# A four-layer graph network: a per-slot wait of GpSimd and later turning of the sums in layer one, a bf16 relation product in layer two

**Profile.** How to read it: one execution, slowest core, us unless ns; L and a number is a source line. 1 busy time by engine, 2 the same in 40 slices (tenths; PEclk the granted TensorE clock), 3 DMA queues, 4 the chain that set the end, 5 groups by cost and what they waited for, 6 DMA issues and landing times. The chain is left out here.

```text
span 9289.8 us, 92434 instructions
## 1 busy us (share of the span) xinstructions
PE 5822.2 (63%) x29451; PEld 4852.4 (52%) x29451; DVE 4944.9 (53%) x10674; ACT 1772.7 (19%) x2700; POOL 6131.0 (66%) x6479
## 2 busy tenths in 40 slices
PE   4555555553477777777566666666435888888884
PEld 3444444442466666666355555555423555555553
DVE  6666666666422222222477777777644555555554
ACT  0000000002100000000300000000013555555553
POOL 5777777770377777777277777777403777777772
PEclk6666666665555555555677777777656888788886
DMA  5443444430222222222255555555302222222221
GB/s 177 110 115 110 115 113 112 115 103 2 50 63 63 63 63 62 63 63 63 85 165 164 165 165 164 164 165 165 88 1 53 74 72 74 72 74 73 74 72 36
DMA packets 388319, 880.26 MB, mean 95 GB/s; under 512 B 134341, under 2 KB 202872, under 8 KB 368224
## 3 DMA queue, kind: packets, MB, share of 16 engines
q0 software_dynamic: 232704, 538.22, 22.5%
q1 hardware_dynamic: 150242, 325.11, 10.6%
q10 hardware_dynamic: 4896, 11.01, 0.3%
HBM read 841.41 MB, written 32.45 MB: 94 GB/s over the span
## 5 line engine op out<-in xcount | busy, mean ns | idle before, releaser
L2097 POOL DMA_INDIRECT TMP<-schnet_table,src_idx x1616 | 1539.7, 953 | 962.2 <-issue 491.9
L1611 POOL DMA_INDIRECT PM<-hgt_kv_table,src_idx x1616 | 1527.7, 945 | 640.8 <-issue 466.0
L639 POOL DMA_INDIRECT PM<-gat_table,src_idx x1616 | 1532.8, 949 | 543.6 <-issue 490.4
L1169 POOL DMA_INDIRECT PM<-gcn_table,src_idx x1004 | 951.0, 947 | 306.0 <-issue 306.0
L1169 POOL DMA_INDIRECT TMP<-gcn_table,src_idx x612 | 577.4, 943 | 550.5 <-POOLq L1032 364.3
L1244 DVE TENSOR_TENSOR AC<-AC,ps 128x128 f32 x101 | 29.1, 289 | 1517.3 <-PE ps L1197 1517.3
L2124 PE MATMUL ps<-PM 128*128 128x128 f32 x3232 | 553.3, 325 | 351.6 <-issue 191.8
L1197 PE MATMUL ps<-TMP,PM 128*128 128x128 f32 x2008 | 480.1, 423 | 438.3 <-DMA PM<-gcn_table,src_idx 438.3
L1185 PEld LDWEIGHTS ps<-rows,xT 16*128 16x128 f32 x3232 | 691.7, 325 | 41.9 <-issue 22.0
L1185 PE MATMUL ps<-rows,xT 16*128 16x8 f32 x3232 | 701.3, 355 | 17.9 <-DVE xT L1231 17.9
L2169 DVE TENSOR_TENSOR PM<-ps,TMP 128x512 f32<-128x512 f32 x404 | 279.4, 692 | 802.1 <-issue 611.3
(11 more groups left out here) (379 smaller groups left out, 9606.2 us busy)
## 6 DMA issues: line engine op xcount, KB each, us to landing
PM<-local_dst_row SPq DMA_DIRECT2D x101, 1024.0 KB
PM<-local_dst_row SPq DMA_DIRECT2D x202, 512.0 KB, 3.9
PM<-in_attrT SPq DMA_DIRECT2D x101, 400.0 KB
PM<-gat_table,src_idx POOLq DMA_INDIRECT x1616
PM<-hgt_kv_table,src_idx POOLq DMA_INDIRECT x1616, 3.0
TMP<-schnet_table,src_idx POOLq DMA_INDIRECT x1616, 2.5
PM<-gcn_table,src_idx POOLq DMA_INDIRECT x1004, 2.5
xT<-in_rel_row SPq DMA_DIRECT2D x101, 128.0 KB, 2.8
```

What stands on the lines that cost most here:

```text
L639: pool.indirect_dma_start(out=g[:, par, t, 0:TAB0], out_offset=None, in_=tab0_d, in_offset=bass.IndirectOffsetOnAxis(ap=src_idx[:, i * ROU ...
L1169: pool.indirect_dma_start(out=g[n % DEEP][:, k, :], out_offset=None, in_=tab1_d, in_offset=bass.IndirectOffsetOnAxis(ap=src_idx[:, n * KT ...
L1611: pool.indirect_dma_start(out=g[:, par, t, 0:2 * P], out_offset=None, in_=kv_d, in_offset=bass.IndirectOffsetOnAxis(ap=src_idx[:, i * ROUN ...
L2097: pool.indirect_dma_start(out=g[:, b, k, :], out_offset=None, in_=tab3_d, in_offset=bass.IndirectOffsetOnAxis(ap=src_idx[:, (i * SLOTS + b ...
```

**Starting point.**

| | before |
|---|---|
| median time | 9291.27 us |
| time of the profiled execution | 9291.85 us |
| span in its profile | 9289.8 us |
| POOL (GpSimd) busy | 6131.0 us (66%), 6479 instructions |
| PE (TensorE matmul) busy | 5822.2 us (63%) |
| DVE (VectorE) busy | 4944.9 us (53%) |
| ACT (ScalarE) busy | 1772.7 us (19%) |
| mean granted TensorE clock | 0.678 of full speed |
| first layer's gathers | 54.7 to 2078.8 us |
| second layer's gathers | 2444.0 to 4463.6 us |

**Reference program.**

```python
# layer 0: attention over the edges that enter a node (4 heads of 32)
h = (x @ W).reshape(n, HEADS, C)
e = leaky_relu(a_s[src] + a_d[dst], 0.2)
m = segment_max(e, dst);  p = exp(e - m[dst]);  z = segment_sum(p, dst)
alpha = p / (z[dst] + 1e-16)
out = segment_sum(h[src] * alpha[:, :, None], dst)
# layer 1: graph convolution
out = segment_sum((dinv[src] * dinv[dst])[:, None] * h[src], dst) + bg
# layer 2 needs, for each edge and each of 8 heads:
attn = attn * rel_scale[edge_rel] / sqrt(16)       # rel_scale is 16 x 8
```

**Patch.** In the first layer GpSimd, having issued a slot's four gathers, waits until all four have landed. The sums of a round go into one PSUM bank by parity, are copied out once, and are turned and added in the next round. The copy and the transpose of the source scores (`alpha`) for the next round are issued ahead of the end of a round. In the second layer the scaled relation table is split into three bf16 pieces stacked on 48 partitions, the one-hot of the edge types is bf16 on the same 48 partitions with two buffers, and the edge types have one buffer in place of two. Cut to its core:

```diff
@@ first layer, GpSimd
                             pool.indirect_dma_start(out=g[:, par, t, 0:TAB0], ...).then_inc(g_ready[par][b], 16)
+                        pool.wait_ge(g_ready[par][b], 16 * KT * (j + 1))
@@ first layer, TensorE
-                    def turn(i, h):
-                        pe.wait_ge(node_copied, 2 * i + h + 1)
-                        pe.wait_ge(acc_step, 3 * i + 7 + h)
-                        nc.tensor.transpose(PS[0][:, h, 0:P], by_node[:, h, 0:P], ident[:, :])
-                        nc.tensor.transpose(PS[0][0:Z0, h, P:2 * P], by_node[:, h, P:GW], ident[:, :]).then_inc(turned, 1)
+                    def turn(i, par):
+                        pe.wait_ge(node_copied, i + 1)
+                        pe.wait_ge(acc_step, 2 * i + 6)
+                        nc.tensor.transpose(PS[0][:, par, 0:P], by_node[:, par, 0:P], ident[:, :])
+                        nc.tensor.transpose(PS[0][0:Z0, par, P:2 * P], by_node[:, par, P:GW], ident[:, :]).then_inc(turned, 1)
+
+                    def scores_t(i):
+                        pe.wait_ge(alpha_kept, i + 1)
+                        pe.wait_ge(seg, seg_base(i))
+                        met(pe, i)
+                        nc.tensor.transpose(raw, alpha[:, :, :].rearrange(flat_q), ident[:, :]).then_inc(raw_t, 1)
...
-                                m = nc.tensor.matmul(PS[1][:, bank, 0:GW], o, row_, start=start, stop=stop)
+                                m = nc.tensor.matmul(PS[1][:, par, 0:GW], o, row_, start=b + k == 0, stop=b + k == SLOTS + KT - 2)
...
                         if not last:
                             dst_scores(i + 1, 0)
+                        if narrow and i > 0:
+                            turn(i - 1, 1 - par)
...
                             sums(i, b, par)
-                            if narrow and b == 2:
-                                turn(i, 0)
-                        if narrow:
-                            turn(i, 1)
+                            if b == 1 and not last:
+                                scores_t(i + 1)
+                        if narrow and last:
+                            turn(i, par)
@@ first layer, ScalarE
+                        if not last:
+                            keep_alpha(j + par, i + 1, 1 - par)
                         if narrow:
-                            for h in range(2):
-                                act.wait_ge(agg, i * SLOTS + 2 * h + 2 + AHEAD)
-                                nc.scalar.copy(by_node[:, h, :], PS[1][:, h, 0:GW]).then_inc(node_copied, 1)
+                            if i >= 2:
+                                act.wait_ge(turned, i - 1)
+                            act.wait_ge(agg, i * SLOTS + SLOTS + AHEAD)
+                            nc.scalar.copy(by_node[:, par, :], PS[1][:, par, 0:GW]).then_inc(node_copied, 1)
@@ first layer, VectorE (add_half twice a round becomes add_round, called in the next round after between(i, 1))
+                    def add_round(i, par):
+                        at = acc2[:, :, bass.ds(first_node(dve, i * ROUND), P)]
+                        dve.wait_ge(turned, i + 1)
+                        dve.wait_ge(acc_step, 2 * i + 8)
                         for d in range(2):
-                            dve.scalar_tensor_tensor(at[:, d, :], at[:, d, :], scale2[:, d:d + 1], PS[0][:, 0, d * P:(d + 1) * P], ALU.mult, ALU.add).then_inc(acc_step, 1)
+                            dve.scalar_tensor_tensor(at[:, d, :], at[:, d, :], scale2[:, d:d + 1], PS[0][:, par, d * P:(d + 1) * P], ALU.mult, ALU.add).then_inc(acc_step, 1)
@@ second layer
-        types = A.take(RW, parts=2 * 32, dtype=I32)
-        oh16 = A.take(RW, parts=2 * 32)
+        KINDS = PIECES * NREL
+        types = A.take(RW, parts=KINDS, dtype=I32)
+        oh16 = A.take(2, RW, parts=KINDS, dtype=BF16)
+        rel, relf, relb = A.take(H2, parts=KINDS), A.take(H2, parts=KINDS), A.take(H2, parts=KINDS, dtype=BF16)
...
-                            m = nc.tensor.matmul(rel_ps[par][:, t, :], oh16[kind_rows(par), t * P:(t + 1) * P], rel_rows[kind_rows(par), :], start=True, stop=True)
+                            m = nc.tensor.matmul(rel_ps[par][:, t, :], oh16[:, par, t * P:(t + 1) * P], relb, start=True, stop=True)
...
-                    dve.tensor_tensor(oh16[kind_rows(par), :], types[kind_rows(par), :], rel_iota[kind_rows(par), :].to_broadcast([NREL, RW]), ALU.is_equal).then_inc(ty_done, 1)
+                def edge_types(i, par):
+                    dve.wait_ge(ty_ready, 16 * (i + 1))
+                    dve.tensor_tensor(oh16[:, par, :], types, rel_iota.to_broadcast([KINDS, RW]), ALU.is_equal).then_inc(ty_done, 1)
```

More of the change, by code:

```diff
@@ L195, in psv @@
                 f"p ({' '.join(names)}) -> p {' '.join(names)}", **dict(zip(names, dims)))
-        rel_rows = rows[:, 2 * P:2 * P + H2]
-        rel = rel_rows[0:NREL, :]
         ref_b = cols[:, 8:12].rearrange("p (a b) -> p a b", a=2)
@@ L219, in build @@
             sem("start_first"), sem("start_round_first"), sem("start_new"), sem("start_late"), sem("start_src"))
-        ld_x, ld_rel = sems("start_x", NC), sem("start_rel")
+        ld_x = sems("start_x", NC)
         c0, v0, w_ready, rows_ready, brk_done, mm, evac, st0, split = (sem("start_consts"), sem("start_dve"), sem("start_w_ready"), sem("start_rows_ready"),
@@ L268, in _ @@
                 sp.dma_start(dst_b, a["dst_new_et"]).then_inc(ld_new, 16)
-                sp.dma_start(rel, a["L2_gnn_rel_scale"]).then_inc(ld_rel, 16)
                 sp.dma_start(src_idx[:, :], a["src_et"][:, 0:T]).then_inc(ld_idx, 16)
@@ L406, in _ @@
                 s.mark(dve.tensor_copy(unit2[:, 1:2], ident[:, Z0 - 1:Z0]))
-                dve.wait_ge(ld_rel, 16)
-                s.mark(dve.tensor_scalar(rel, rel, 1.0 / float(np.sqrt(C2)), None, ALU.mult))
                 s.settle()
@@ L685, in round_ @@
                         base = seg_base(i)
[L686 to L689, removed]
                         pe.wait_ge(seg, base + 4)
@@ L720, in round_ @@
                             sums(i, b, par)
-                            if narrow and b == 2:
-                                turn(i, 0)
-                        if narrow:
-                            turn(i, 1)
+                            if b == 1 and not last:
+                                scores_t(i + 1)
+                        if narrow and last:
+                            turn(i, par)
                     for b in range(SLOTS):
                         dst_scores(0, b)
+                    scores_t(0)
                     rounds(pe, round_, narrow)
@@ L733, in program, with keep_alpha, round_ @@
                 def program(narrow):
-                    def round_(j, i, par, last):
+                    def keep_alpha(j, i, par):
                         for b in range(SLOTS):
                             act.wait_ge(g_ready[par][b], 16 * KT * (j + 1))
-                        act.wait_ge(seg, seg_base(i))
                         nc.scalar.copy(alpha, g[:, par, :, P:P + H0]).then_inc(alpha_kept, 1)
+                    def round_(j, i, par, last):
                         act.wait_ge(seg, seg_base(i) + 20)
@@ L743, in round_ @@
                         nc.scalar.activation(g[:, par, :, P:P + H0], sx, ACT.Exp).then_inc(weighed, 1)
+                        if not last:
+                            keep_alpha(j + par, i + 1, 1 - par)
                         if narrow:
-                            for h in range(2):
-                                act.wait_ge(agg, i * SLOTS + 2 * h + 2 + AHEAD)
-                                nc.scalar.copy(by_node[:, h, :], PS[1][:, h, 0:GW]).then_inc(node_copied, 1)
+                            if i >= 2:
+                                act.wait_ge(turned, i - 1)
+                            act.wait_ge(agg, i * SLOTS + SLOTS + AHEAD)
+                            nc.scalar.copy(by_node[:, par, :], PS[1][:, par, 0:GW]).then_inc(node_copied, 1)
+                    act.wait_ge(seg, seg_base(0))
+                    keep_alpha(0, 0, 0)
                     rounds(act, round_, narrow)
@@ L818, in round_ @@
                         between(i, 1, last)
+                        if narrow and i > 0:
+                            add_round(i - 1, 1 - par)
                         dve.wait_ge(carry_mm, 4 * i + 2)
@@ L846, in round_ @@
                         dve.wait_ge(carry_mm, 4 * i + 4)
+                        if narrow:
+                            dve.wait_ge(acc_step, 2 * i + 8)
                         s.link(dve.tensor_tensor(scale2, down_p, unit2[:, :], ALU.add))
@@ L853, in round_ @@
                         if narrow:
-                            at = acc2[:, :, bass.ds(first_node(dve, i * ROUND), P)]
-                            for h in range(2):
-                                add_half(at, i, h)
+                            if last:
+                                add_round(i, par)
                             return
@@ L1118, in build @@
```

(51 more changed lines are left out.)

**Outcome.** New time over old: 1.0792, so slower.

The changed kernel takes 10028.21 us (median of eight runs, 10012.51 to 10033.37) against 9290.77 us of the kernel before (eight runs, 9289.7 to 9291.71). The ratio is 1.0792 with a 95% interval of 1.078 to 1.0804: slower by 737 us.

A forecast was written before the change was run, and what follows sets the result against it. GpSimd's gathers were taken to set the first layer's pace. The new wait added 3.65 us for each of 404 slots, 1475 us in all, and the other terms together nothing, giving 10760 us, range 10150 to 10900.

The forecast's parts named there:

- The gathers set the pace: First layer: GpSimd's 1616 gathers, 1.25 us each, 20.0 us a round, are the path; work moved on TensorE, ScalarE, VectorE is off it.
- With nothing issued behind it a gather is seen to land after 4.9 us: First layer's new wait: a slot takes 8.65 us where four steps take 5.0, 3.65 us more for 404 slots, 1475 us.
- The two readings of the long kind: Distances from last gather to use of its data: 5.09 us at the first layer's end, 4.69 us at the second's.
- A landing of 2.84 us, from the first round: Alternative for the new wait, bounding the range below: a slot costs 1.6 us more, 640 us in all, time 9930 us.
- Everything else has more room: First layer: as a round of gathers grows from 20.0 to about 34.6 us, all other work has more room than before.
- The turning of the sums a round later: First layer's end: the later turn, one copy instead of two and the alpha copy a round ahead save some 2 us.
- The range, 10150 to 10900 us: Range around the predicted 10760 us for the whole kernel; the 9930 us case was said to bound it below.
- The way to no loss: At GpSimd's wait the four gathers have already landed, as if transfers paced issue; only the shorter ends count: 9287 us.

**Why the prediction was wrong.**

The main cause of the outcome: GpSimd sets the pace of the first layer, and a wait for the landing of each slot's four gathers leaves it idle for 1.86 to 1.90 us in most slots where it had been idle 0.30 us. Added alone to the kernel before, this wait made it 10121.2 us, and the change without it took 9304.1 us, against 9298.3 us of the kernel before on the same chip. With nearly as many waits that each looked one slot back, the time was 9307.1 us: the exposed landing is the cost, not the instruction.

- *The gathers set the pace, and work moved on the other engines is off the path.* Right without the wait, where all of it came to 6 us that the interval does not tell from nothing. The bf16 relation product took 642 us from TensorE's busy time in the second layer, and that layer's gathers spanned 2019 us as before.
- *With nothing issued behind it a gather is seen to land after 4.9 us, so a slot costs 3.65 us more and the layer 1475 us.* This term of the sum failed. It was more than twice too large: a slot costs 1.56 us more (2.8 us from the fourth gather's start to the next slot), 630 us in all, and with 101 us of collisions with a broadcast, told of below, 731 us, against 737 us in the medians. That the wait exposes the landing was right, and its price was read off the wrong rows. All the long distances at the layers' ends were those of padding tiles, whose 128 indices all name row 0. With the padding's source rows spread, the last copy of the first layer began 2.54 us after the last gather instead of 4.67, and the last sums of the second layer 2.49 us after instead of 4.84. The two readings of the long kind agreed because they shared this property; I took their place at the end of the stream, which they shared too, for the cause.
- *A landing of 2.84 us, from the first round, gives 640 us and 9930 us.* Put down as the bound, and it was nearly the truth. The Trainium skill, page DMA: Bandwidth & Descriptors, section Anatomy of one DMA — SWDGE (gpsimd) path, has a fixed cost of about 2.0 us and bytes over 436 GB/s for a DMA of this kind; for 128 rows of 552 bytes I work out an estimate of 2.2 us from it. The trace of the changed kernel has a median of 2.5 us from issue to landing, 0.3 us above it and far from 4.9.
- *Everything else has more room.* Wrong once the wait is there. In the kernel before, GpSimd ran ahead, and with the same broadcast in every round it idled 0.30 us on average before a slot. With the wait every delay of a fourth gather stops the pace, and one transfer a round, the 1,024 KB broadcast of destination rows, met it. The change's new order moves that broadcast against the gathers: in the kernel before with the wait alone GpSimd idled 3.72 us before slot 2, in the changed one 2.87. Holding the broadcast back until slot 1 had landed brought these to 1.98 and 1.92 us and the two kernels to 9971.1 and 9947.7 us. So 81 us of the changed kernel's loss are that collision. The rest of the change returned 85 us of the wait's 823; with the broadcast out of the way it returned 23, so some 62 of the 85 are the phase of the broadcast. The Trainium skill, page DMA: Bandwidth & Descriptors, section SWDGE vs HWDGE vs iDMA, says that the two kinds of queue take turns inside each DMA engine. The trace shows both at work in such a collision, the broadcast's queue with 54.4% of the engines' time and the gathers' with 10.3%; in which order their packets were served no run here shows.
- *The turning of the sums a round later saves some 2 us at the layer's end.* No saving is seen: from the last gather of the first layer to the first of the second it is 365.2 us before and 365.9 us after.
- *The range, 10150 to 10900 us.* Its lower end was set 220 us above the 9930 us that the prediction itself had worked out for the shorter landing, though the rows of a normal, undisturbed gather were those of the first round. The measured 10028 us lies between the two.
- *The way to no loss: the gathers have landed when GpSimd comes to its wait.* Rightly held unlikely. That holds only when the wait looks one slot back.

**What to carry to other kernels.**

An engine that issues transfers and sets the pace must not wait for its own last transfer; a wait that looks one slot back cost 3 us here, against the same kernel without a wait, where waiting for the slot just issued cost 737 to 823. Once such a wait is in, the phase of every other large transfer matters, and holding a broadcast back by about 1.5 to 3.6 us was worth 81 and 143 us. Before a latency is read off the end of a stage, see whether its last pieces are padding.

**What the runs showed of the hardware.**

A gather whose 128 indices are all the same row lands late: its data was first used 4.67 and 4.84 us after its start at the ends of the two layers, and after 2.54 and 2.49 us when only these indices were spread over rows. The view of the DMA queues of the changed kernel, over the 8 us from 2800 us (ordinary rows) and the 6 us from 2810 us (padding):

```profile
DMA packets 128, 0.28 MB, mean 35 GB/s; under 512 B 64, under 2 KB 64, under 8 KB 128
## 3 DMA queue, kind: packets, MB, share of 16 engines
q0 software_dynamic: 128, 0.28, 16.8%
```

```profile
DMA packets 88, 0.18 MB, mean 30 GB/s; under 512 B 47, under 2 KB 47, under 8 KB 88
## 3 DMA queue, kind: packets, MB, share of 16 engines
q0 software_dynamic: 88, 0.18, 49.9%
```

The share times 16 engines and the stretch, divided by the packets, is 0.17 us of engine time for an ordinary packet and 0.54 us for one of the padding. The first stretch holds one gather that names row 0 for 86 of its 128 indices. With spread rows, the last gathers of the layer, in the 6 us from 2794 us, give 0.12 us:

```profile
q0 software_dynamic: 74, 0.14, 9.0%
```

Why repeated reads of one row are slow was not tried.

How much a collision costs depends on tenths of a microsecond. In the rows shown above, with the broadcast issued 0.91 us before the fourth gather GpSimd idled 3.57 us, with 0.73 us after it 2.93, with 1.19 us after it 1.88, which is the undisturbed time. All rounds of the changed kernel say the same: issued 1.0 to 1.25 us after the fourth gather (44 rounds), the broadcast left a mean idle time of 1.94 us, at 0.5 to 0.75 us (35 rounds) 3.35, and at 0.25 to 0.5 us (11 rounds) 4.82, the worst.
